# Where in SBUF the operands of TensorE begin: unused blocks between the buffers

## The chip, the cores and the metric

The kernel runs on all eight cores of one Trainium2 chip; no core talks to another. Each core writes 128 of the 1024 tokens: core c gets the tokens up to the end of its own chunk, padded in front with zeros, and all cores run the same program. The metric is the device time of the slowest core in microseconds; before the change it is 732.77, the median of three runs (732.44 to 733.59).

## The reference, cut to what matters

One Mamba-2 style layer and one feed-forward layer over 1024 tokens of width 512:

```python
h = x * rsqrt(mean(x*x) + eps) * norm_w
proj = einsum('bsd,od->bso', h, in_proj_w)        # 8192 gate, 8192 hidden, 1024 B, 1024 C, 128 dt
hid, B, C = split(silu(causal_conv(hBC, conv_w, conv_b)))      # 4 taps
dt = softplus(dt + dt_bias); A = -exp(A_log)
# chunks of 128 tokens: the part inside a chunk, plus what earlier chunks leave in the state
y = Y_diag + Y_off + Dp * hid                     # from C, B, decays and hid * dt, 128 heads of 64
y = groupnorm(y * silu(gate)) * gnorm_w           # 8 groups of 1024 channels
x = layernorm(x + (x + einsum('bsd,od->bso', y, out_proj_w)))
x = layernorm(x + down(silu(gate_ffn(x)) * up(x)))             # weights int32 with scales, 1376 wide
```

All matrices are float32. The kernel gets close to that precision from TensorE by splitting most factors into a high part, rounded to the fp32r type, and a low part (value minus high part), and by adding three products: high x high, high x low, low x high.

## The kernel before, in words

The normalised tokens are turned once and stay in SBUF as `h_hi` and `h_lo`, four blocks of 128 features x 1024 tokens. Sums and differences of token blocks for a Strassen-like scheme (seven products instead of eight for a pair of channel tiles and two token halves) lie in `t_hi` and `t_lo`.

The main loop goes over 72 tiles of 128 projected channels (8 groups of one B tile and eight hidden tiles). Twelve are projected plainly (`project`), sixty in 30 pairs by `product_1` to `product_7`. In each of these matmuls the weights are the stationary operand (128 columns, `w_hi`, `w_lo`, `s_lo`) and the tokens the moving one (512 columns). A projected tile goes through four taps of the convolution on ScalarE and VectorE, then `turn` transposes it in eight blocks of 128 x 128 with `ident` as the moving operand. Hidden tiles are weighted and split into `hs_hi`, `hs_lo`. Between the products TensorE does smaller jobs in an order written out by hand (`MISC_JOBS` and the calls of the tensor block): `prefix` (stationary: C x B of a chunk, `cb_hi`, `cb_lo`; moving: 256 columns of `hs_hi`, `hs_lo`), `project_gate` (stationary: tokens of the own chunk in `h_hi`, `h_lo`; moving: 256 columns of `g_hi`, `g_lo`, in two pieces of 128), `within_chunk` (stationary `decay`, moving 64 columns of `hid_dt`), `project_c` (stationary `w_c`, moving 132 columns of `h_own`), `turn_y` (`ident` against `y`) and `out_proj` (stationary: `y_hi`, `y_lo`; moving: 512 columns of output weights, `wo_hi`, `wo_lo`). Behind the last tile comes the feed-forward part (`ffn_up`, `ffn_down`) in plain fp32.

In `out_proj` the output weights of the last two of 16 halves, and the transposed y of the last but one, lie in other buffers (`w_hi`, `w_lo`, `s_lo`; `last_y_hi` in `conv`), since those are free by then. The high parts are rounded by ScalarE and the low parts subtracted by GpSimd. Weights are loaded by DMAs of SyncE, 256 KB each, in a fixed order.

`sb(name, shape, dtype)` gives each buffer the next free bytes of every partition, in the order of the calls. Buffers opened in an `ExitStack` of their own that is closed at once share their bytes with what follows. The blocks ahead of `h_own` (`h_hi`, `h_lo`, `t_hi`, `t_lo`, `hs_hi`, `hs_lo`, `f_raw`, `decay`, `y`, `hid_dt`) all have sizes that are multiples of 512 bytes. `h_own` has 4 x 132 words of 4 bytes, 2112 bytes, which is 4 x 512 + 64. `par` has 8 x 58 words, 1856 bytes, which is 3 x 512 + 320. The sizes of the others up to `ones` are multiples of 512 bytes.

In the trace a matmul of the code that takes plain fp32 shows as two instructions (22 of L3372 for 11 calls of `ffn_down`), one in fp32r and a transpose as one. Line 2671 is the matmul in `three_passes` (used by `project`, `project_gate`, `prefix`), 2717 the one in `product`, 2837 the transpose in `turn`, 2887 to 2889 are `out_proj`, 3372 is `ffn_down`.

Of the kernel before, what the change touches and what calls it, by code (L numbers as in the profile page):

```python
# [25 lines left out]
P = 128  # L26
# [105 lines left out]
def build(nc, x, valid, norm_w, in_w, params, dt_bias, a_log, d_heads, out_w, w_ffn, s_ffn, s_down, out):  # L132
    cs_rows = nc.dram_tensor("cs_rows", (HEADS, P), F32).ap()

    with ExitStack() as ctx:  # L135
        def sb(name, shape, dt=F32, where=ctx):
            return where.enter_context(nc.sbuf_tensor(name, shape, dt))
# [36 lines left out]
        hid_dt = sb("hid_dt", [P, 2, HALF_CH])  # L174

        h_own = sb("h_own", [P, K_TILES, C_COLS])
        landing = ExitStack()
        w_raw = sb("w_raw", [P, 2, 2 * K_TILES * P], F32, landing)
        s_raw = sb("s_raw", [P, 2, 4 * QUARTER], F32, landing)
# [11 lines left out]
        g_raw = sb("g_raw", [P, 4, K_TILES, P], F32, arriving)  # L191
        arriving.close()
        g_lo = sb("g_lo", [P, 4, K_TILES, P], F32R)
        coming = ExitStack()
        wo_raw = sb("wo_raw", [P, WO_SLOTS, D_MODEL], F32, coming)
        coming.close()
        wo_lo = sb("wo_lo", [P, WO_SLOTS, D_MODEL], F32R)
        wo_hi = sb("wo_hi", [P, WO_SLOTS, D_MODEL], F32R)
        last = ExitStack()
        sb("under_last_y", [P, (N_TILES - 1) % CONV_SLOTS * TOKENS], F32, last)  # L200
        last_y_hi = sb("last_y_hi", [P, 4 * P], F32R, last)
# [5 lines left out]
        a_tok = sb("a_tok", [P, CHUNKS, HEADS], F32, sums)  # L207
        to_end = sb("to_end", [P, PRE, HEADS], F32, sums)
        sums.close()
        cb_hi = sb("cb_hi", [P, 2, PRE, P], F32R)  # L210
        cb_lo = sb("cb_lo", [P, 2, PRE, P], F32R)
        cb = sb("cb", [P, 2, P])
# [1 line left out]
        d_row = sb("d_row", [P, HEADS])  # L214
        gate = sb("gate", [P, 2, 512])
        sq = sb("sq", [P, 512], BF16)
        y_hi = sb("y_hi", [P, 4, P], F32R)
        y_lo = sb("y_lo", [P, 4, P], F32R)
        out_half = sb("out_half", [P, D_MODEL])
# [3224 lines left out]
```

## Time and profile before

| what | value |
|---|---|
| median of 3 runs | 732.77 us (732.44 to 733.59) |
| the profiled execution, its own time | 732.99 us |
| its span, slowest core (0) | 731.3 us; all cores 727.2 to 731.3 |
| granted TensorE clock, core 0 | 0.994 of 2.4 GHz |
| TensorE matmul / weight load busy | 709.6 us (97%) / 606.6 us (83%) |
| VectorE, ScalarE, GpSimd busy | 567.6, 558.7, 584.0 us (78, 76, 80%) |
| DMA | 75.70 MB, queue q1 35.2% of 16 engines' time |

The span is from the first to the last instruction; what lies around it is 732.99 - 731.3 = 1.7 us. Matmuls are pipelined: the duration of one overlaps the next, so what a matmul costs is read from the distance between two starts, and "busy" says only that there was always one in flight.

### The profile page before, as it was taken

What the parts mean: (1) busy time and instruction counts of PE and PEld (TensorE: products, weight loads), DVE (VectorE), ACT (ScalarE), POOL (GpSimd) and SP (SyncE); (2) the same over time, 40 slices, a digit from 0 to 9 for tenths busy, and PEclk for the clock granted to TensorE, in tenths of its full rate; (3) what the DMA queues carried; (4) which work ended last, traced back from release to release, by engine and by line L of the source; (5) the groups of instructions that cost most, each with busy time, mean ns of one, the idle gap of its engine ahead of it and who ended that gap; (6) DMA issues with size and microseconds to landing.
All of it is one profiled execution on the core that took longest, in us unless ns stands there. A gap on an engine that the chain in (4) does not pass through costs nothing. (4 is left out here: it accounts for less than half of the span.)

```text
span 731.3 us, 12002 instructions; the slowest of 8 cores (727.2 to 731.3 us)
## 1 busy us (share of the span) xinstructions
PE 709.6 (97%) x4178; PEld 606.6 (83%) x4178; DVE 567.6 (78%) x901; ACT 558.7 (76%) x888; POOL 584.0 (80%) x416
## 2 busy tenths in 40 slices
PE   7999999999999999999999999999999999999997
PEld 6778888878888788878888888888888888888885
DVE  2696775878877887889877887889878887878743
ACT  5876887888867788888858788798868888779441
POOL 2379999979995899979888899989699899858600
PEclk8999999999999999999999999999999999999999
DMA  7323215161415425151433414242322423313930
GB/s 235 117 76 98 66 40 159 37 166 44 122 49 125 114 55 152 46 165 43 130 61 119 135 48 145 50 152 57 132 87 87 117 87 103 98 59 97 339 113 16
DMA packets 36573, 75.70 MB, mean 104 GB/s; under 512 B 4512, under 2 KB 5024, under 8 KB 36512
## 3 DMA queue, kind: packets, MB, share of 16 engines
q1 hardware_dynamic: 36512, 74.92, 35.2%
q8 instruction: 34, 0.56, 0.3%
q14 instruction: 27, 0.22, 0.1%
HBM read 74.57 MB, written 0.33 MB: 102 GB/s over the span
## 5 line engine op out<-in xcount | busy, mean ns | idle before, releaser
L2079 DVE SCALAR_TENSOR_TENSOR conv<-proj,par,conv 128x1023 f32<-128x1023 f32 (+2 forms) x216 | 275.5, 1281 | 44.6 <-ACT conv L1276 39.3
L780 POOL TENSOR_TENSOR hs_lo<-hs_f,hs_hi 128x896 fp32r<-128x896 f32 x63 | 133.7, 2125 | 25.4 <-DVE decay L2185 13.3
L1276 ACT ACTIVATE conv<-proj,par 128x1024 f32<-128x1024 f32 x72 | 86.8, 1205 | 50.8 <-PE proj L2717 46.6
L2717 PE MATMUL proj<-h_hi,w_hi 128*128 128x512 f32 x240 | 97.7, 407 | 3.9 <-POOL s_lo L736 2.3
L2151 DVE TENSOR_TENSOR hs_f<-turn,weight 128x512 f32<-128x512 f32 (+1 forms) x128 | 73.6, 617 | 29.3 <-PE turn L2837 28.6
L2717 PE MATMUL proj<-h_lo,w_hi 128*128 128x512 f32 x240 | 94.8, 395 | 0.0
L1282 ACT ACTIVATE conv<-conv 128x1024 f32<-128x1024 f32 x72 | 76.0, 1055 | 12.4 <-DVE conv L2079 12.0
L790 POOL TENSOR_TENSOR g_lo<-g_raw,g_hi 128x512 fp32r<-128x512 f32 x64 | 81.5, 1302 | 3.5 <-DVE decay L2185 3.5
L736 POOL TENSOR_TENSOR s_lo<-s_raw,w_hi 128x1024 fp32r<-128x1024 f32 x30 | 72.3, 2412 | 5.8 <-ACT w_hi L1200 5.7
L2717 PE MATMUL proj<-t_hi,w_hi 128*128 128x512 f32 x180 | 75.4, 419 | 1.3 <-ACT proj L1221 1.1
L808 POOL TENSOR_TENSOR wo_lo<-wo_raw,wo_hi 128x512 fp32r<-128x512 f32 x56 | 71.3, 1303 | 0.0
L2717 PE MATMUL proj<-t_hi,s_lo 128*128 128x512 f32 x180 | 71.2, 395 | 0.0
L2717 PE MATMUL proj<-h_hi,w_lo 128*128 128x512 f32 x180 | 71.1, 395 | 0.0
L2717 PE MATMUL proj<-t_lo,w_hi 128*128 128x512 f32 x180 | 71.1, 395 | 0.0
L2837 PEld LDWEIGHTS turn<-ident,conv 128*128 128x128 f32 x512 | 59.4, 141 | 10.7 <-ACT conv L1282 2.3
L2837 PE MATMUL turn<-ident,conv 128*128 128x128 f32 x512 | 66.4, 273 | 1.4 <-DVE hid_dt L2157 0.7
L1311 ACT ACTIVATE hs_hi<-hs_f 128x896 fp32r<-128x896 f32 x64 | 60.4, 945 | 3.5 <-DVE hid_dt L2157 3.5
L2671 PE MATMUL misc<-hs_hi,cb_hi 128*128 128x256 f32 x224 | 62.8, 280 | 0.2 <-issue 0.2
L2671 PE MATMUL misc<-hs_lo,cb_hi 128*128 128x256 f32 x224 | 62.2, 278 | 0.0
L2671 PE MATMUL misc<-hs_hi,cb_lo 128*128 128x256 f32 x224 | 62.1, 277 | 0.0
L732 POOL TENSOR_TENSOR w_lo<-w_raw,w_hi 128x768 fp32r<-128x768 f32 x30 | 55.4, 1848 | 3.5 <-DVE decay L2185 2.3
L2717 PEld LDWEIGHTS proj<-h_hi,w_hi 128*128 128x128 f32 x240 | 45.1, 188 | 14.7 <-issue 4.3
(230 smaller groups left out, 1856.3 us busy)
## 6 DMA issues: line engine op xcount, KB each, us to landing
w_raw<-in_w SPq DMA_DIRECT2D x72, 256.0 KB, 3.8
g_raw<-in_w SPq DMA_DIRECT2D x64, 256.0 KB, 4.4
wo_raw<-out_w SPq DMA_DIRECT2D x56, 256.0 KB, 4.4
f_raw<-w_ffn SPq DMA_DIRECT2D x11, 768.0 KB, 16.6
decay<-cs_rows SPq DMA_DIRECT2D x16, 512.0 KB, 5.2
xs<-x SPq DMA_DIRECT2D x4, 512.0 KB, 7.4
w_c<-in_w SPq DMA_DIRECT2D x8, 256.0 KB, 2.7
s_raw<-out_w SPq DMA_DIRECT2D x4, 256.0 KB, 3.1
```

What stands on the lines that cost most here:

```text
L736: nc.gpsimd.tensor_tensor(s_lo[:, j % 2, :], s_raw[:, j % 2, :], w_hi[:, j % 2, 768:].bitcast(F32), ALU.subtract).then_inc(wlo_ready, 1)
L780: nc.gpsimd.tensor_tensor(hs_lo[:, p % 2, :, part], hs_f[:, p % 2, :, part], hs_hi[:, p % 2, :, part].bitcast(F32), ALU.subtract).then_inc ...
L790: nc.gpsimd.tensor_tensor(flat(g_lo[:, q, :, :]), flat(g_raw[:, q, :, :]), flat(g_hi[:, q, :, :]).bitcast(F32), ALU.subtract).then_inc(glo ...
L808: nc.gpsimd.tensor_tensor(lo, out_raw(t)[0], hi.bitcast(F32), ALU.subtract).then_inc(wolo_ready, 1)
L1276: nc.scalar.activation(conv[:, k % CONV_SLOTS, :], proj[bank_of(k)][:, :], ACT.Identity, scale=tap_col(g, ct, TAPS - 1), bias=bias_col(g, ...
L1282: nc.scalar.activation(ct, ct, ACT.Silu).then_inc(silu_ready, 1)
L1311: nc.scalar.activation(hs_hi[:, p % 2, :, part], hs_f[:, p % 2, :, part], ACT.Copy).then_inc(hshi_ready, 1)
L2079: nc.vector.scalar_tensor_tensor(dst[:, back:], src[:, 0:TOKENS - back], tap_col(g, ct, TAPS - 1 - back), dst[:, back:], ALU.mult, ALU.add)\
L2151: nc.vector.tensor_tensor(per_head(hs_f[:, p % 2, c0:c1, m % 2 * P:m % 2 * P + P], True), src, wt, ALU.mult)
L2671: ins = nc.tensor.matmul(out_ap, lhs[a](i), rhs[b](i), start=j == 0, stop=j == len(products) - 1)
L2717: ins = nc.tensor.matmul(dst, (quarter_hi, quarter_lo)[a](j, n, i), tokens[b](i), start=start and i + a + b == 0, stop=i + a == 2, skip_gr ...
L2837: ins = nc.tensor.transpose(dst, chunk, ident[:, :])
```

## The change

Five blocks that nothing reads or writes are put between the buffers. Nothing else changes: the same instructions, waits, shapes and order.

```diff
         h_own = sb("h_own", [P, K_TILES, C_COLS])
+        sb("under_w_raw", [P, 48])
         landing = ExitStack()
         w_raw = sb("w_raw", [P, 2, 2 * K_TILES * P], F32, landing)
...
         g_lo = sb("g_lo", [P, 4, K_TILES, P], F32R)
+        sb("under_wo_raw", [P, 64])
         coming = ExitStack()
         wo_raw = sb("wo_raw", [P, WO_SLOTS, D_MODEL], F32, coming)
...
         wo_hi = sb("wo_hi", [P, WO_SLOTS, D_MODEL], F32R)
+        sb("under_conv", [P, 16])
         last = ExitStack()
...
         sums.close()
+        sb("under_cb_hi", [P, 48])
         cb_hi = sb("cb_hi", [P, 2, PRE, P], F32R)
...
         sq = sb("sq", [P, 512], BF16)
+        sb("under_y_hi", [P, 64])
         y_hi = sb("y_hi", [P, 4, P], F32R)
```

In bytes of each partition the blocks are 192, 256, 64, 192 and 256, together 960. Measured from the start of `h_hi` and taken modulo 512 (called the phase below), the buffers begin at:

| buffers | before | after |
|---|---|---|
| `h_hi` to `h_own` (tokens, `t_*`, `hs_*`, `f_raw`, `decay`, `y`, `hid_dt`) | 0 | 0 |
| `w_*`, `s_*`, `w_c`, `g_*` | 64 | 256 |
| `wo_raw`, `wo_lo`, `wo_hi` | 64 | 0 |
| `conv`, `last_y_*`, `c_feat`, `a_tok`, `to_end` | 64 | 64 |
| `cb_hi`, `cb_lo`, `cb`, `ecs`, `d_row`, `gate`, `sq` | 64 | 256 |
| `y_hi`, `y_lo`, `out_half`, `acc`, `weight`, `par` | 64 | 0 |
| `cs`, `csT`, `ident`, `tri`, `below`, `ones`, `cols` | 384 | 320 |

## Rows read from the trace of the kernel before

**Rows 1.** The page: span, busy time of each engine, clock by 40 slices.
```profile
span 731.3 us, 12002 instructions; the slowest of 8 cores (727.2 to 731.3 us)
PE 709.6 (97%) x4178; PEld 606.6 (83%) x4178; DVE 567.6 (78%) x901; ACT 558.7 (76%) x888; POOL 584.0 (80%) x416
PEclk8999999999999999999999999999999999999999
```

**Rows 2.** Waits of TensorE, longest in total first: total us, times, longest.
```profile
PE turn L2690 <- DVE xs L2039: 4.4, 2, 3.6
PE proj L2717 <- POOL s_lo L736: 2.3, 4, 1.2
```

**Rows 3.** Busy time by stretch, 60 to 680 us (columns PE, PEld, DVE, ACT, POOL, clock, DMA).
```profile
60.00:680.00 620.00, 611.69 (x3631) 527.25 (x3629) 504.10 (x792) 497.86 (x771) 545.97 (x372) 1.00 0.34 97
```

**Rows 4.** Timeline of TensorE, a pair's products: start us, duration us, line.
```profile
401.05 0.39 PE L2717 MATMUL proj<-h_hi,w_hi 128*128 128x512 f32 x1
...
403.85 0.27 PE L2837 MATMUL turn<-ident,conv 128*128 128x128 f32 x1
```

**Rows 5.** Timeline of TensorE, one output projection of 12 matmuls and what follows.
```profile
404.95 0.39 PE L2888 MATMUL misc<-wo_lo,y_hi 128*128 128x512 f32 x1
...
406.11 0.39 PE L2887 MATMUL misc<-wo_hi,y_hi 128*128 128x512 f32 x1
...
407.47 0.39 PE L2717 MATMUL proj<-t_hi,w_hi 128*128 128x512 f32 x1
```

**Rows 6.** Groups by line and shape: count, busy us, mean ns of one.
```profile
L2717 PE MATMUL proj<-h_lo,w_hi 128*128 128x512 f32 x240 | 94.8, 395 | 0.0
L2888 PE MATMUL misc<-wo_lo,y_hi 128*128 128x512 f32 x56 | 21.9, 391 | 0.0
L2887 PE MATMUL proj<-w_hi,y_hi 128*128 128x512 f32 x3 | 1.2, 389 | 0.0
```

**Rows 7.** Busy time by stretch (columns as in rows 3), and two starts inside the first.
```profile
393.03:394.43 1.40, 1.40 (x8) 1.12 (x7) 1.08 (x6) 1.40 (x4) 1.40 (x1) 1.00 0.00 0
405.18:407.47 2.29, 2.29 (x11) 1.88 (x10) 1.45 (x4) 2.29 (x3) 2.13 (x3) 1.00 0.00 0
...
393.73 0.39 PE L2717 MATMUL proj<-h_hi,w_hi 128*128 128x512 f32 x1
...
394.43 0.28 PE L2671 MATMUL misc<-g_hi,h_hi 128*128 128x256 f32 x1
```

**Rows 8.** Timeline of TensorE, within one prefix and within one gate projection.
```profile
399.12 0.28 PE L2671 MATMUL misc<-hs_lo,cb_hi 128*128 128x256 f32 x1
...
395.49 0.28 PE L2671 MATMUL misc<-g_hi,h_hi 128*128 128x256 f32 x1
```

**Rows 9.** Timeline of TensorE: transposes, and two plain fp32 instructions of 512 columns.
```profile
403.85 0.93 PE L2837 MATMUL turn<-ident,conv 128*128 128x128 f32 x7
721.23 1.02 PE L3372 MATMUL misc<-f_raw,conv 128*128 128x512 f32 x2
```

**Rows 10.** Groups by line and shape: 256 columns, transposes, small products.
```profile
L2671 PE MATMUL misc<-hs_lo,cb_hi 128*128 128x256 f32 x224 | 62.2, 278 | 0.0
L2671 PE MATMUL misc<-g_hi,h_lo 128*128 128x256 f32 x128 | 35.8, 280 | 0.0
L2837 PE MATMUL turn<-ident,conv 128*128 128x128 f32 x512 | 66.4, 273 | 1.4 <-DVE hid_dt L2157 0.7 <-ACT conv L1282 0.6
L2808 PE MATMUL misc<-h_own,w_c 128*128 128x132 f32 x64 | 8.5, 276 | 0.0
L3372 PE MATMUL misc<-f_raw,conv 128*128 128x512 f32 x22 | 11.3, 598 | 0.0
```

**Rows 11.** Groups of GpSimd by shape: mixed phases of the operands, and equal ones.
```profile
L797 POOL TENSOR_TENSOR y<-y,gate 128x512 f32<-128x512 f32 x15 | 19.6, 1306 | 10.9 <-DVE y L2210 10.9
L808 POOL TENSOR_TENSOR wo_lo<-wo_raw,wo_hi 128x512 fp32r<-128x512 f32 x56 | 71.3, 1303 | 0.0
```

**Rows 12.** DMA issues: KB each, median us from issue to landing.
```profile
w_raw<-in_w SPq DMA_DIRECT2D x72, 256.0 KB, 3.8
```

## The prediction

> **What bounds the kernel now.** I read the page first [rows 1]. TensorE has a matmul in flight for 97% of the span, at full clock in 39 of 40 slices, and the other three compute engines are at 76 to 80%. The second view is the waits of TensorE [rows 2]: the longest, 4.4 us, belongs to the first microseconds of the kernel, and the next, on GpSimd's low parts, is 2.3 us over four times. The third is the busy time of the main loop, 60 to 680 us [rows 3]: TensorE 611.7 of 620 us, GpSimd as the next one 546.0, or 88%. So the end of the kernel is set by how fast TensorE takes its own instructions, not by anything that it waits for. Since the change moves addresses alone, the question is whether the distance between two starts of matmuls (the pitch) depends on addresses.
>
> The fourth view, the timeline, says that something of this kind exists. Twelve fp32r matmuls of 512 columns in a pair's products start from 401.05 to 403.85 us [rows 4]: 2.80 / 12 = 0.2333 us each. Inside an output projection the same form takes (406.11 - 404.95) / 5 = 0.2320 us at first and (407.47 - 406.11) / 6 = 0.2267 us from then on [rows 5]. Shape, type, clock and the weight load beside it are the same. What differs is the phase (the table in the section on the change): in the products the moving tokens are at 0 and the stationary weights at 64, in the output projection both are at 64. It holds over the kernel, by durations: a duration is the pitch plus 0.162 us (0.395 and 0.233 in the one, 0.389 and 0.227 in the other). The products and plain projections have means of 395 ns, the output projections 391, and the late ones that follow one another, where TensorE is long settled, 389 [rows 6]. Nor is it the DMAs or the engines beside it: from 393.03 to 394.43 us, with no DMA at work and the others no busier than in the fast stretch, three product pitches still make (394.43 - 393.73) / 3 = 0.2333 us [rows 7].
>
> A second pair of cases, with 256 columns, has the two phases the other way round. In `prefix` (moving 0, stationary 64) 17 pitches from 399.12 to 401.05 us make 0.1135 us each; in `project_gate` (moving 64, stationary 0, two pieces) 9 pitches from 394.43 to 395.49 make 0.1178 us [rows 4, 7, 8].
>
> **How I read this.** TensorE reads two streams of a partition at once, the moving operand and the weights of the next matmul. If they meet in one part of the memory, one of them waits. With both at the same phase the streams settle after some five matmuls into a step without loss, 0.2267 us; with the weights 64 bytes ahead they do not, and each matmul loses 6.6 ns, which at 4 bytes a column and 2.4 GHz is the time of 63 bytes. A distance of 0 and one of 64 bytes are all that the trace shows for this form. Half of 512 is the farthest from both, and if the memory repeats after 256 bytes or less it is the same as 0, the good case. This is the reason for a gain, and it is an extrapolation.
>
> **The change part by part.**
>
> *Projection weights, 64 to 256.* The instructions concerned are L2717 with 240 + 240 + 4 x 180 + 60 = 1260 and L2671 with 104 + 104 + 96 + 8 = 312 matmuls of 512 columns, 1572 together, 1572 x 0.2333 = 367 us or half the span. If they come to the settled step: 1572 x 6.6 ns = 10.4 us. If they behave as the output projections do over their whole length, whose runs of 12 pay the settling each time: 395 - 391 = 4 ns, 6.3 us. I take the middle, 8.3 us, since the runs of products are as short (other jobs stand between them) but nobody knows whether a distance of 256 needs the settling. On the other side, the step could go up: in the trace the highest pitches of these products alternate around 0.236 us, 2.7 ns more, +4.2 us; and it could fall to that of plain fp32 with 512 columns, below as a rival. All of this lies on the path.
>
> *Gate weights, 64 to 256, against tokens at 0.* 16 halves x 24 = 384 matmuls. If the 4.3 ns between 0.1178 and 0.1135 go away, 1.7 us; if they belong to the two pieces of the moving operand, nothing. Upwards, another 4.3 ns, +1.7 us. I take the gain, as the shapes are otherwise the same size.
>
> *C x B, 64 to 256, against hidden tokens at 0.* 32 pairs x 21 = 672 matmuls, at 0.1135 us, the step of 256 columns that corresponds to 0.2267 for 512. So I expect nothing. If they take the gate's step, 672 x 4.3 ns = +2.9 us; the lower end is the transposes' (0.93 - 0.273) / 6 = 0.110 us [rows 9, 10], -2.4 us.
>
> *Output weights and y, both 64 to 0.* 16 x 12 = 192 matmuls, still with one phase for both; nothing. The ends are the products' step, +6.6 ns x 192 = 1.3 us, and the settled one throughout, 4 x 192 = 0.8 us less. In the last output projections the weights stand in `w_hi` at 256 with y at 0: 24 of the 192, too few to matter.
>
> *Transposes: `ident` 384 to 320 against `conv`, which stays at 64.* 620 instructions (512 of the tiles, 64 of y, 44 at both ends). They start 0.110 us apart in `turn` [rows 9], as short as the shortest things that TensorE does here, and 192 bytes lie between the two streams (64 against 384), 256 after; nothing; the ends are those of the small fp32 products, whose durations are 276 against 273 ns [rows 10]: 3 x 620 = 1.9 us either way. `project_c` (64 instructions) and the feed-forward (f_raw and y at 0, `conv` at 64) hold at most 64 x 3 ns = 0.2 us.
>
> *Other engines.* GpSimd takes 1303 ns for 512 elements with all operands at one phase and 1306 with `y` at 0 and `gate` at 64 [rows 11], and it has 12% of its time in the loop free. VectorE and ScalarE change in the same way and have still more room. The loads of 256 KB land in 3.8 us [rows 12] and were issued whole tiles ahead; if their cover were gone, it would show as waits of ScalarE on DMA. Zero for all of it, up to +1 us.
>
> Sum: -8.3 - 1.7 = -10.0 us of TensorE's own time. Not all arrives. With TensorE 1.5% faster, the others' share in the loop rises to about 90% for GpSimd, and the waits of [rows 2] grow; I take off an eighth, 1.2 us (ends: nothing, and a third, 3.3 us). That leaves -8.8 us. Against the profiled execution's own 732.99 us (span 731.3 plus 1.7 around it) this is 724.2; that execution is 0.2 above the median of the runs, so 724.0 us.
>
> A rule of the Trainium skill speaks against any gain. The page "TensorE: Matmul & The Clock Gate", section "Step-by-step: what each phase is for", has it that TensorE reads the two operands through two independent ports and that loading the next weights takes no bandwidth from the running matmul. By it the time would stay at 732.8. The trace disagrees in that two loops of one form differ by 6.6 ns, though it doesn't show that the address is why; this is the third rival.
>
> **The rivals.**
>
> 1. *The step falls to that of an undisturbed stream.* Two plain fp32 instructions of 512 columns take 1.02 us with 0.598 for the last, so 0.42 us between them [rows 9, 10]; if each passes its columns twice (estimated: 2 x 512 / 2.4 GHz is 0.427), 512 columns cost 0.213 to 0.216 us. At 0.215 the 1572 lose 18 ns each, 28 us, with gate and prefix at the transposes' 0.110 us another 3.1 + 2.4. Of 34 us a third is given back, as GpSimd would be at 93%: 711 us. For it: 0.2267 is still 6% above 512 columns at full clock. Against: even the settled output projection and the prefix have just this 17/16 of the pure column time (544 of 512 cycles, 272 of 256), at two different distances, which looks like a cost of fp32r itself.
> The page named above gives a gap of 216 ns for 512 columns at full clock (section "Back-to-back issue gap"); by that the result would be this rival's.
>
> 2. *Half a period off is a bad place (slower).* If the two reads meet where they are 256 apart, because the weight stream runs ahead or behind by about half of what repeats, the products go to the 0.236 us that they already show every second time (+4.2 us), `prefix` takes the gate's 0.1178 (+2.9), and the output projection, no longer near the weights' phase at its ends, nothing. That is 740 us. It decides from about 1 ns more per matmul of 512 columns (+1.6 us). For it: the gate, with its phase 64 the other way, is the slower of the 256-column cases, so distance alone does not help. Against: the same phase, which is the same place under a period of 256, is the best row in the trace.
>
> 3. *Nothing.* The difference of 6.6 ns comes from something other than the phase, such as the upper part of the addresses or the kind of job. Then 732.8 us, within 0.5. For it: the two loops take the same order of high and low parts, but from other buffers, and nobody has moved one of them alone. Against: `prefix` goes through the same function, in the same order, as the plain projections, and is at the low step.
>
> **How the numbers follow.** Forecast (gain of 4 to 12 us, 720.5 to 729) 0.48; rival 1 0.12; rival 2 0.19; rival 3 0.15; the remaining 0.06 is a smaller gain of 0.5 to 4 us. Faster by over 0.2% (1.5 us, about what a measurement of this kernel can tell from no change): 0.48 + 0.12 + 0.06 = 0.66. Within 0.2%: 0.15. Slower: 0.19. The forecast alone would have 720.5 to 729. The range that leaves 2 in 10 out reaches past the forecast into both neighbours: down to 713, which leaves out most of rival 1, and up to 739, which leaves out the worse half of rival 2.
>
> **What would show each step.** In the timeline of the changed kernel twelve product matmuls should take 2.72 to 2.76 us instead of 2.80, and the groups of 512-column products should have a mean duration of 389 to 391 ns instead of 395. The gate's group should fall from 280 to about 276 ns, the prefix stay at 278 [rows 10], the output projections stay at 391, transposes at 273. TensorE's busy time should fall by nearly as much as the span; if it falls by much more, the gain went into waits, most likely on GpSimd's `s_lo` and `hs_lo`. A mean of 395 for the products means rival 3, 398 or more rival 2, 378 rival 1. The forecast is wrong in its root if the products' step does not move.

## The result, and the profile after

The changed kernel takes 730.8 us in the median of 8 runs (729.3 to 732.8); beside it the kernel before took 733.4. The ratio is 0.9968, with an interval of 0.9954 to 0.9981: 2.3 us faster, where the prediction's sum has 8.8. Twelve later runs gave 0.9975 [0.9963, 0.9987]. Executions in which the cores of a die were granted a lower clock, up to 810 us here, are left out of the ratios. The sign is settled, and so is the miss: the gain is a quarter of the one forecast.

The page of the changed kernel, and its busy time from 60 to 680 us (columns as in [rows 3]):
```profile
span 729.5 us, 12002 instructions; the slowest of 8 cores (722.8 to 729.5 us)
PE 707.2 (97%) x4178; PEld 611.0 (84%) x4178; DVE 566.3 (78%) x901; ACT 558.0 (76%) x888; POOL 584.3 (80%) x416
...
60.00:680.00 620.00, 611.50 (x3649) 533.06 (x3648) 505.15 (x793) 498.73 (x775) 549.17 (x374) 1.00 0.31 97
```
To see: TensorE is busy for 97% as before [rows 1, 3]. The stretch holds 3649 starts in place of 3631, so the loop got through a little more work in the same time, and nothing else stands out. GpSimd's instructions keep their size: 549.17 / 374 = 1.468 us each, 545.97 / 372 = 1.468 before. VectorE's largest group has a mean of 1281 ns in both pages.

The groups by line and shape (count, busy us, mean ns) that answer to [rows 6, 10]:
```profile
L2722 PE MATMUL proj<-h_lo,w_hi 128*128 128x512 f32 x240 | 93.9, 391 | 0.0
L2676 PE MATMUL misc<-hs_lo,cb_hi 128*128 128x256 f32 x224 | 63.3, 283 | 0.0
L2676 PE MATMUL misc<-g_hi,h_lo 128*128 128x256 f32 x128 | 36.2, 283 | 0.0
L2893 PE MATMUL misc<-wo_lo,y_hi 128*128 128x512 f32 x56 | 21.9, 390 | 0.0
L2842 PE MATMUL turn<-ident,conv 128*128 128x128 f32 x512 | 66.4, 273 | 1.4 <-DVE hid_dt L2162 0.7 <-ACT conv L1287 0.6
```
The products fell from 395 to 391 ns, the upper end of the 389 to 391 forecast. The prefix rose from 278 to 283 ns and the gate from 280 to 283, where 278 and 276 were forecast. Output projections and transposes hold.

The timeline of TensorE says the same in starts (start us, duration us, line). The distance between two starts is the pitch; the pitch that a row of equal matmuls comes to is called its step: seven settled pitches, the whole gate of one half, a prefix, and the twelve products of a pair behind it.
```profile
388.00 0.39 PE L2722 MATMUL proj<-t_lo,w_hi 128*128 128x512 f32 x1
...
389.58 0.39 PE L2722 MATMUL proj<-h_hi,w_lo 128*128 128x512 f32 x1
...
394.14 0.28 PE L2676 MATMUL misc<-g_hi,h_hi 128*128 128x256 f32 x1
...
397.02 0.40 PE L2722 MATMUL proj<-h_hi,w_hi 128*128 128x512 f32 x1
...
398.40 0.28 PE L2676 MATMUL misc<-hs_hi,cb_hi 128*128 128x256 f32 x1
...
400.92 0.40 PE L2722 MATMUL proj<-h_hi,w_hi 128*128 128x512 f32 x1
...
403.67 0.71 PE L2842 MATMUL turn<-ident,conv 128*128 128x128 f32 x5
```
Settled products: (389.58 - 388.00) / 7 = 0.226 us, against 0.2333 in [rows 4]. The twelve behind the prefix: 403.67 - 400.92 = 2.75 us, against 2.80. But the prefix has 21 in 2.52 us, 0.1200 each where [rows 4, 8] have 0.1135, and the gate 24 in 2.88 us, also 0.1200, where they have 0.1178.

**Own time and waits.** Below, the starts of all matmuls of a trace are added up. A pitch over a bound (0.345 us for 512 columns, 0.225 for 256) is counted as the usual pitch of its kind plus a wait; the sum without the waits is TensorE's own time. The sums are mine, not a view of the profile; each is a mean over the 8 cores of one profiled execution (a second one of the changed kernel had 695.6 in place of 695.7), and its two parts sum to the time from the first matmul to the last.

| us | own | waits | proj x1572 | prefix x672 | gate x384 |
|---|---|---|---|---|---|
| before | 698.9 | 23.2 | 238.7 ns | 115.7 | 118.2 |
| after | 695.7 | 23.1 | 234.6 | 120.5 | 119.9 |

The products: 1572 x 4.1 ns = -6.4 us. The prefix: 672 x 4.8 = +3.2. The gate: 384 x 1.7 = +0.65. Output projections (235.8 to 234.1 ns) and transposes (101.9 to 101.4) give -0.3 each. Together -3.2 us, of which -2.3 arrived. Two questions are left: why 256 columns went the other way, and what a microsecond of TensorE is worth here.

### The profile page after: what moved, and what is told of

The parts are those of the page before. It is cut to its first block and busy times, and to the rows that moved or that the text cites. A ratio compares the mean times of both kernels' runs of the same rounds, so it can differ in the third digit from the quotient of the medians.

```text
span 729.5 us, 12002 instructions; the slowest of 8 cores (722.8 to 729.5 us)
## 1 busy us (share of the span) xinstructions
PE 707.2 (97%) x4178; PEld 611.0 (84%) x4178; DVE 566.3 (78%) x901; ACT 558.0 (76%) x888; POOL 584.3 (80%) x416
## 5 line engine op out<-in xcount | busy, mean ns | idle before, releaser
L2084 DVE SCALAR_TENSOR_TENSOR conv<-proj,par,conv 128x1023 f32<-128x1023 f32 (+2 forms) x216 | 275.4, 1281 | 44.5 <-ACT conv L1281 39.2
```

Source lines behind the costliest of these rows:

```text
L2084: nc.vector.scalar_tensor_tensor(dst[:, back:], src[:, 0:TOKENS - back], tap_col(g, ct, TAPS - 1 - back), dst[:, back:], ALU.mult, ALU.add)\
```

## The experiments

**TensorE alone, by distance.** A kernel of its own issues series of 36 fp32r matmuls, one source line each, in the order of high and low parts of `three_passes`. Only the start of the weights, of the moving operand or of both differs.
```
for o in (0, 8, 16, ..., 120):      # written out, 4 bytes a step of 1
    matmul(ps, s[:, o + t*128 : ...], m[:, t*512 : ... + 512])
for o in (0, 8, 16, ..., 120):      # the same with 256 columns, whole and in two pieces
```


> A kernel that computes nothing of the reference: TensorE alone runs 56 series of 36 fp32r matmuls, high and low parts in the order of the projections, from buffers that hold the same kinds of data, and only the start of the stationary or the moving operand differs between series. Series 1 to 16 have 512 columns with the stationary operand 0, 32, 64, ... 480 bytes ahead of the moving one modulo 512, series 17 to 32 the same with 256 columns, 33 to 48 with 256 columns in two pieces of 128; then both operands shifted alike, and the moving one shifted alone. Theory (the two reads of TensorE meet, and what counts is the distance modulo 512 and the length of the moving operand): distances of 0, 64 and 256 bytes repeat the steps of the real kernels, that is 227, 233 and 227 ns for 512 columns once settled, and 113 ns at 64 and 120 at 256 for 256 columns; other distances have steps of their own; shifting both alike changes nothing. Rival (the step goes with the kind of job or with what surrounds it in the real kernel): all 16 series of one shape have one step, within 1 ns. A second rival: the start of the moving operand alone decides, so the first 16 series are alike and the shifted ones differ.

Timeline of TensorE: the first instruction of a series and of the next. L86 is 512 columns with the weights 64 bytes ahead, L92 256 bytes ahead; L100 is 256 columns at 0, L102 at 64.
```profile
35.81 0.40 PE L86 MATMUL ps<-m_hi,s_hi 128*128 128x512 f32 x1
44.21 0.39 PE L87 MATMUL ps<-m_hi,s_hi 128*128 128x512 f32 x1
...
86.03 0.39 PE L92 MATMUL ps<-m_hi,s_hi 128*128 128x512 f32 x1
94.20 0.39 PE L93 MATMUL ps<-m_hi,s_hi 128*128 128x512 f32 x1
...
152.81 0.28 PE L100 MATMUL ps<-m_hi,s_hi 128*128 128x256 f32 x1
157.12 0.28 PE L101 MATMUL ps<-m_hi,s_hi 128*128 128x256 f32 x1
...
161.38 0.28 PE L102 MATMUL ps<-m_hi,s_hi 128*128 128x256 f32 x1
165.62 0.28 PE L103 MATMUL ps<-m_hi,s_hi 128*128 128x256 f32 x1
```
8.40 / 36 = 233.3 ns at 64 bytes, 8.17 / 36 = 226.9 at 256; with 256 columns 4.31 / 36 = 119.7 at 0 and 4.24 / 36 = 117.8 at 64. All series, settled steps in ns:

| weights ahead, bytes | 0 | 32 | 64 | 96 | 128 | 160 | 192 | 224 |
|---|---|---|---|---|---|---|---|---|
| 512 columns | 226.7 | 233.3 | 233.3 | 234.4 | 232.5 | 233.3 | 228.9 | 233.2 |
| 256 columns | 120.0 | 118.4 | 117.8 | 117.2 | 118.6 | 120.0 | 117.8 | 117.8 |

From 256 to 480 bytes every value repeats to within 0.2 ns. Both operands shifted by 64 or 256 bytes: 226.7 and 120.0, as unshifted. Two pieces of 128 columns: as 256 whole. So the addresses do it, by their distance and not by where both lie, with a period of 256 bytes; the move from 64 to 256 is a move to 0. And the distance of 0, the best for 512 columns, is with 160 the worst for 256. The expectation missed one of its steps: it had 113 ns for 256 columns at 64, and 117.8 came. One series, with the moving operand at 256 and the weights at 64, which is 64 ahead modulo 256, took 113.3 ns with 256 columns, the step of [rows 4, 8]: at one distance there are two steady steps.

**C x B alone back to its old place.** All of the change but `cb_hi` and `cb_lo`, which stand at 64 again, and with them the small buffers up to `sq` (`cb`, `ecs`, `d_row`, `gate`).
```
-        sb("under_cb_hi", [P, 48])
...
-        sb("under_y_hi", [P, 64])
+        sb("under_y_hi", [P, 112])
```


> The changed kernel, but C x B (and with it gate and ecs) begins at phase 64 again, as before the change; all others stay where the change put them. Theory (the missing gain is in the prefix, whose step rose from 113.4 to 120.0 ns for 256 columns): the prefix's mean duration returns from 284 to 278 ns, 672 x 5.5 to 6.6 ns = 3.7 to 4.4 us of TensorE's time, and the time falls to 727 us (ratio to the kernel before 0.991 to 0.993). Rival (the gain of the projections was eaten by waits on other engines, whatever the prefix does): the prefix gets short but the time stays at 730 to 731 us (ratio 0.996 to 0.997), with longer waits of TensorE.

**C x B alone moved**, with the same small buffers, in the kernel before.
```
+        sb("under_cb_hi", [P, 48])
...
+        sb("under_y_hi", [P, 80])
```


> The kernel before with one part of the change alone: C x B (with cb, ecs, d_row, gate, sq) begins at phase 256, all others where they were. Theory: 3.7 to 4.4 us slower than the kernel before (ratio 1.004 to 1.006), the prefix at 283 to 284 ns, the projections still at 395. Rival (waits cover it): the ratio is 1.000 to 1.002 although the prefix takes 284 ns.

**Projection weights alone moved**, in the kernel before. The second block brings the gate's weights and all behind them back to 64.
```
+        sb("under_w_raw", [P, 48])
...
+        sb("under_g_hi", [P, 80])
```


> The kernel before with one part of the change alone: the projection weights (w_raw to w_c) begin at phase 256, the gate's weights and all others at 64 as before. Theory: the products go from 395 to 391 ns (233.3 to a settled 226.7), the prefix stays at 278, and 1572 x 4.1 ns = 6.4 us of TensorE's time are saved, of which at least 5 arrive: 727 to 728.5 us (ratio 0.991 to 0.994). Rival (waits on GpSimd and VectorE give most back): ratio 0.996 or more, TensorE's waits 3 us or more longer than the 15 of the kernel before.

The three, timed together (the columns proj, prefix and gate are mean pitches in ns, as above):

| kernel | ratio [95%] | own us | waits us | proj | prefix | gate |
|---|---|---|---|---|---|---|
| C x B back | 0.9970 [0.9951, 0.9989] | 693.9 | 24.9 | 234.7 ns | 117.5 | 119.9 |
| C x B alone | 1.0004 [0.9981, 1.0026] | 701.2 | 20.7 | 238.6 | 120.2 | 118.1 |
| weights alone | 0.9980 [0.9964, 0.9997] | 694.1 | 26.4 | 235.0 | 117.2 | 117.9 |

The parts do to TensorE's steps what the scan says of the direction: the weights take 3.7 ns off the products, C x B adds 4.5 ns to the prefix. But the prefix does not come back to 115.7 when C x B is back at 64; it stops at 117.5. And the time does not follow: all three theories missed it, and in all three kernels the rival's value came. C x B alone costs TensorE 2.3 us and the kernel nothing measurable. The weights alone give TensorE 4.8 us and the kernel 1.5; 3.2 us went into waits. Waits of TensorE (total us, times, longest) with the weights alone, to be held against the second line of [rows 2]:
```profile
PE proj L2719 <- POOL s_lo L738: 5.4, 8, 1.9
PE proj L2719 <- ACT proj L1223: 2.9, 6, 1.6
```

**Why one distance has two steps.** The same series of 256 columns, each behind a series of 512 at distance 0, one at 64, and small plain ones.
```
512 columns at 0   ; 256 columns at o        # o = 0, 16, 32, ... bytes
512 columns at 64  ; 256 columns at o
ones @ ones        ; 256 columns at o
```


> TensorE alone, nothing of the reference: series of 24 fp32r matmuls of 256 columns with the stationary operand 0, 16, 32, ... 240 bytes ahead, each distance three times: right behind 24 matmuls of 512 columns at distance 0, behind 24 of 512 columns at distance 64, and behind 6 plain fp32 products; at the end 512 columns at 0 to 240 bytes in steps of 16. Theory (some distances have two steady steps, and the matmuls ahead choose): at 64 bytes the series behind 512 columns at distance 64 goes to 113.3 ns and the one behind the settled 512 columns at distance 0 stays at 117.8; at 0 bytes it is 120.0 whatever came before. Rival (the step of a series is set by its own distance alone): all three series of a distance have one step. For 512 columns the distances of 0 and 192 bytes stay the only ones under 230 ns unless a finer distance shows another.

At 64 bytes the step was 117.8 ns behind all three, so the expectation of 113.3 behind the series at 64 missed. That series had ended in pitches that alternate between 231 and 236 ns. In the eight cores of the traces of before, 190 of 256 prefixes run at 113 ns and 66 at 118; with the weights alone moved, 102 and 154. Where products stand just ahead of a prefix, last pitches of 234, 233, 233 or 236, 231, 236 go with 113; 231, 236, 231 and the settled 227 go with 118. So the next kernel varies what stands just ahead.
```
512 columns at 64, n = 22, 23, 24, 25 of them ; 21 of 256 columns at 64
512 columns at 0,  n = 22, 23, 24, 25 of them ; 21 of 256 columns at 64
```


> TensorE alone, nothing of the reference. First part: 21 fp32r matmuls of 256 columns with the stationary operand 64 bytes ahead, behind 22, 23, 24 and 25 matmuls of 512 columns at 64 bytes, then behind as many at 0 bytes, each time after six plain fp32 products. Second part: 12 matmuls of 512 columns at 0, 16 or 240 bytes, then 21 of 256 columns at 0 to 240 bytes in steps of 16, then 12 of 512 again. Theory (the state that the matmuls of 512 columns leave decides between the two steps of the 256-column ones; in the traces of the real kernels a pitch of 231, 236, 231 ns ahead of a prefix leads to 118 and one of 236, 231, 236 or 234, 233, 233 to 113): behind 512 columns at 64 bytes an even and an odd count lead to different steps, 117.8 and 113.3, and behind settled ones at 0 bytes all four lead to 117.8. Rival (in this kernel the step of a distance is always the same, and the 113 of the real prefix comes from its other addresses): all eight series make 117.8. The second part has no forecast; it is to show which pair of distances gives TensorE the least time for projections and prefix together.

Timeline of TensorE: 21 matmuls of 256 columns at 64 bytes, behind 23 at 64 (L89) and behind 23 at 0 (L101), each with the line that follows, and on core 0 behind 22 at 64 (L86).
```profile
34.65 0.28 PE L89 MATMUL ps<-m_hi,s_hi 128*128 128x256 f32 x1
37.05 1.50 PE L90 MATMUL ps<-ones 128*128 128x128 f32 x12
...
71.37 0.28 PE L101 MATMUL ps<-m_hi,s_hi 128*128 128x256 f32 x1
73.84 1.50 PE L102 MATMUL ps<-ones 128*128 128x128 f32 x12
...
25.59 0.28 PE L86 MATMUL ps<-m_hi,s_hi 128*128 128x256 f32 x1
28.07 1.50 PE L87 MATMUL ps<-ones 128*128 128x128 f32 x12
```
2.40 us against 2.47 for the same 21 instructions on the same addresses. Behind 512 columns at 0, all four series settle at 117.8 ns on all eight cores. Behind 512 columns at 64 it is 113.3 ns in 29 of 32 cases; behind 22 of them the cores 0, 1 and 4 settle at 117.8 (2.48 us on core 0). So history decides, and not by an odd or even count, as the theory had it. What goes with the step are the last pitches: on those three cores they are 231, 236, 231 ns, and so they are, to 1 ns, on all eight cores of the TensorE-alone kernel ahead of this one, where 117.8 came; in the 29 cases they are 236, 231, 236 or 234, 233, 233. This is at least part of why moving the weights alone slows the prefix: products that have settled at their good step leave a state in which the prefix at 64 takes 117.8. The 102 prefixes that still run at 113 there stand mostly behind products that had not settled.

**A distance that might serve both.** In further pairs 256 columns at 64 settled at 113.3 ns behind 512 at a distance of 240. There 24 of 512 columns had settled at 226.7 ns, though the twelve just ahead of that series ran at about 228.5. So the projection weights stand at 240 in place of 256, all else at 64 as before, the gate's weights too.
```
+        sb("under_w_raw", [P, 44])
...
+        sb("under_g_hi", [P, 84])
```


> The kernel before with the projection weights at phase 240 and all else at 64, as before. The series of TensorE alone say: 512 columns at 240 bytes settle at 226.7 ns and leave a state from which 256 columns at 64 bytes go to 113.3 to 114 (prefix) and at 192 bytes to 113.4 (the gate's distance, tokens at 0 against weights at 64). Theory: TensorE's own time is 1572 x 4.1 = 6.4 us less in the projections, 384 x 4.4 = 1.7 in the gate, about nothing in the prefix, together 8 us less than before and 5 less than in the changed kernel; of this between a third and all arrives: 725.5 to 730 us, ratio 0.990 to 0.996. Rival (only the changed kernel's 3 us of TensorE's time can be had, what is saved beyond goes into waits): ratio 0.996 to 0.998, TensorE's waits 4 us or more above the changed kernel's.

Ratio 0.9992 [0.9978, 1.0006]; own time 696.4, waits 22.4; products 235.2 ns, prefix 118.8, gate 120.2, output projections 237.5. The forecasts from the scans for prefix and gate missed, by 5 to 7 ns, and with them the time, for which 0.990 to 0.996 was expected. The changed kernel itself, timed beside it:

> The changed kernel itself, for its ratio on the same chip as the others: 0.9968 as before, within 0.002.

0.9975 [0.9963, 0.9987], own 695.6, waits 23.7.

**What GpSimd holds.** `gate_lo` makes 8 columns only of the low parts of the gate's weights, and the gate projection reads the high parts twice; GpSimd's 64 subtractions of 512 columns (1302 ns each, 81.5 us) take 204 ns each, 11.6 us, and TensorE's instructions stay the same in count and shape. The second kernel has the weights moved besides.
```
-  tensor_tensor(flat(g_lo[:, q, :, :]), flat(g_raw[:, q, :, :]), ...)
+  tensor_tensor(g_lo[:, q, 0, 0:8], g_raw[:, q, 0, 0:8], ...)
...
-  ... [lambda t, q=q: g_hi[...], lambda t, q=q: g_lo[:, q:q + 2, t, :]]
+  ... [lambda t, q=q: g_hi[...], lambda t, q=q: g_hi[:, q:q + 2, t, :]]
```


> The kernel before with little work for GpSimd: the low parts of the gate's weights are computed for 8 of 512 columns and TensorE takes the high parts in their place, so that the gate lacks its low part of the weights while TensorE has the same matmuls at the same phases. GpSimd loses about 64 x 1.0 us of its 584. It is the base for the run with the moved weights. Theory (waits on GpSimd make the give-back): TensorE's waits on the low parts go away and the time falls by 2 to 5 us against the kernel before (ratio 0.993 to 0.997). Rival (GpSimd does not matter): ratio 0.999 to 1.001.

> The same lightened kernel with the projection weights at phase 256 and all else at 64. TensorE's own time is 4.7 us shorter, as in the run with only the weights moved. Theory (there the waits on GpSimd gave back two thirds): now 4 us or more arrive, that is a ratio at least 0.0055 below that of the lightened kernel with the weights at 64. Rival (the give-back has another cause, or the saving on TensorE is not what counts): the two lightened kernels differ by 0.001 to 0.003, as the full ones do.

The kernel before, lightened: 0.9974 [0.9960, 0.9987], own time 698.2 in place of 698.9. So 0.0026 x 733 = 1.9 us come with less work for GpSimd, inside the 2 to 5 expected at its lower end, on a kernel whose TensorE is busy for 97% either way. With the weights moved as well: 0.9939 [0.9919, 0.9960], own 694.0; 4.2 us of own time bring 2.1 by the medians (730.95 and 728.82), 2.6 by the ratios. The two ratios differ by 0.0035, between the theory's 0.0055 and the rival's 0.001 to 0.003, and their intervals decide for neither.

**More of GpSimd away.** `split_out_lo` too works on 8 columns only, and the output projection reads the high part of the weights twice. One kernel with the addresses of before, one with the projection weights at 240, and, later, the one with C x B back. The first edit stands in all three as well, and none of them computes the full result.
```
-  tensor_tensor(lo, out_raw(t)[0], hi, SUB)
+  tensor_tensor(lo[:, 0:8], out_raw(t)[0][:, 0:8], hi[:, 0:8], SUB)
...
-  matmul(dst, y_high, w_low)
+  matmul(dst, y_high, w_high)
```


> The kernel before with GpSimd freed further: of the low parts of the gate's weights and of the output weights 8 columns of 512 are computed and TensorE takes the high parts in their place, so the result lacks both low parts while TensorE has as many matmuls at the same phases. GpSimd loses 128 x 1.0 us. It is the base for the next run. If GpSimd alone made the loop's waits: a ratio of 0.985 to 0.99, as the 13 us of waits in the loop mostly go; if the waits are spread over ScalarE and VectorE: 0.995 to 0.998, as with the gate's part alone (0.9974).

> The same freed kernel with the projection weights at phase 240. Theory (with GpSimd out of the way TensorE's saving arrives whole): its ratio is at least 0.009 below that of the freed kernel with the weights at 64, 7 of the 8 us. Rival (half of what TensorE saves turns into waits on ScalarE and VectorE in any case): the two differ by 0.004 to 0.006.

> The variant of the changed kernel with C x B at phase 64 and GpSimd freed as before: of the low parts of the gate's and the output weights 8 of 512 columns are computed, and TensorE takes the high parts instead. TensorE's own time is 5 us below the freed kernel with the old layout (0.993). Theory (GpSimd holds the floor in the full kernel): here 3.5 to 5 us arrive, ratio 0.986 to 0.9885. Rival (the layouts give back half in any case): ratio 0.989 to 0.991.

| kernel | ratio [95%] | median us | own us | waits us |
|---|---|---|---|---|
| addresses of before | 0.9930 [0.9910, 0.9949] | 727.0 | 697.4 | 17.8 |
| weights at 240 | 0.9900 [0.9881, 0.9918] | 725.4 | 695.4 | 19.7 |
| weights at 256, C x B at 64 | 0.9899 [0.9885, 0.9912] | 725.2 | 693.0 | 20.4 |

The kernel with the addresses of before, 60 to 680 us, and the chain that ended last, by engine:
```profile
60.00:680.00 620.00, 612.85 (x3662) 531.31 (x3661) 499.90 (x802) 499.33 (x777) 413.92 (x374) 1.00 0.34 99
...
PE 71%; DVE 9%; issue 8%; ACT 7%; DMA 2%; POOL 1%; SPq 0%; POOLq 0%; ACTq 0%; DVEq 0%
```
With GpSimd down from 546 to 414 us of 620, the kernel is 5.1 us faster, with TensorE's own time 1.5 us shorter. Its ratio of 0.9930 lies between the two expectations. The kernel with the weights at 240 missed both of its own (0.009 or 0.004 to 0.006 below, 0.0030 came); of the 8 us of own time on which they rest only 2.0 were there.

The 5.1 us need not all come from GpSimd's own work. A group of VectorE got shorter without being changed. Here it is in the kernel before and in the freed kernel, on the slowest core of each:
```profile
L2185 DVE SCALAR_TENSOR_TENSOR decay<-decay,cb 128x1024 f32<-128x1024 f32 x16 | 29.3, 1830 | 8.5 <-ACT decay L1331 8.4
...
L2185 DVE SCALAR_TENSOR_TENSOR decay<-decay,cb 128x1024 f32<-128x1024 f32 x16 | 23.9, 1491 | 9.7 <-ACT decay L1331 9.7
```
That is 5.4 us less of VectorE, and 1322 ns each in the freed kernel with C x B back. How much of the gain comes by this way, and how much by GpSimd's own results being ready sooner, no run separates.

The chain, which the pages of before and after lose behind their last instructions, can be followed in the freed kernel with the addresses of before: 71% TensorE, and 16% still VectorE and ScalarE. Even then the 4.4 us that the addresses of the kernel with C x B back take off TensorE bring 1.9 by the medians, 2.3 by the ratios (the two were not timed together); the theory had 0.9860 to 0.9885 for it, and the value came at the rival's. The longest wait of TensorE in that kernel is now on ScalarE:
```profile
PE proj L2721 <- ACT proj L1225: 3.6, 7, 2.0
```

**TensorE's work alone, less.** The kernel before, but `prefix` computes two of its three products (it leaves out the low part of C x B times the high part of the hidden tokens): 224 matmuls less, everything else the same.
```
-  products = [(a, b, i) for i in range(n_k) for a, b in ((0, 0), (0, 1), (1, 0))]
+  products = [(a, b, i) for i in range(n_k) for a, b in ((0, 0), (0, 1), (1, 0))[:passes]]
...
-  three_passes(dst[:, 0:2 * P], [... cb ...], [... hs ...], PRE)
+  three_passes(dst[:, 0:2 * P], [... cb ...], [... hs ...], PRE, passes=2)
```


> The kernel before, in the old layout, whose prefix leaves out the third product (low part of C x B times high part of the hidden tokens): 224 matmuls of 256 columns fewer, 224 x 113.4 to 118 ns = 25 to 26 us less on TensorE, and the work of all other engines in full. Theory (other engines set a floor close under the time before): less than half of it arrives, 722 to 729 us, ratio 0.985 to 0.994, and TensorE's waits on low parts of GpSimd are the longest. Rival (TensorE's time arrives nearly whole, as the prediction assumed with seven eighths): 708 to 712 us, ratio 0.966 to 0.971.

1.0001 [0.9982, 1.0021]. Both expectations missed: the theory had 0.985 to 0.994, the rival 0.966 to 0.971. The trace is read on six cores, without 4 and 5 (granted clock 0.983 and 0.988). On those six the own time is 674.4 us, 24.5 less than before, and the waits are 46 in place of 23.2. The spans of the six have a mean of 727.8 us, those of the same cores before 729.3: if anything 1.5 of 24.5 us arrived. The clock does not hide the rest: its mean over the executions behind the ratio was 0.9936 against 0.9971 before, by which I estimate 0.0035 x 674 = 2.4 us. Core 2: waits, and the stretch of [rows 3].
```profile
PE proj L2717 <- POOL s_lo L736: 8.9, 8, 2.6
PE proj L2717 <- DVE conv L2079: 4.6, 9, 1.5
PE proj L2717 <- ACT proj L1221: 4.2, 9, 1.0
...
60.00:680.00 620.00, 593.82 (x3429) 504.97 (x3428) 506.52 (x795) 498.64 (x777) 548.05 (x374) 1.00 0.33 97
```
To see: TensorE's busy time in these 620 us is 18 us less than in [rows 3], while VectorE, ScalarE and GpSimd do in them what they did before (x795, x777, x374). The loop runs at the same pace; nearly every microsecond that TensorE saves in the prefix, it waits. All three of the others appear among the releasers. The run says this of the prefix's time; what a microsecond of the products is worth it doesn't show.

## Why the prediction was right and wrong

*The reading of the pitches, right.* That one form of matmul takes 0.2333 us in one place and 0.2267 in another because of where its operands lie was inferred from [rows 4, 5]. The scan shows it with nothing else changed, so rival 3 is out as a mechanism. The Trainium skill ("TensorE: Matmul & The Clock Gate", section "Step-by-step: what each phase is for") has it that loading the next weights takes no read bandwidth from the running matmul. The scan disagrees: between 226.7 and 233.3 ns only the distance of the two addresses differs. The extrapolation to 256 bytes held as well, in the way given as a possibility: the step repeats after 256. That the two reads meet in one part of the memory is still a picture; no run looks inside. Rival 2 had the harm in the wrong place, at half a period, though its term for the prefix, +2.9 us, is nearly what came. Rival 1 did not occur anywhere: 226.7 is the lowest step of 512 fp32r columns in any series.

*The size of the projections' term, off.* I took the middle, 8.3 us; 6.4 arrived, the lower end, which was worked out from the output projections. In the kernel a distance of 0 still needs its settling: behind the prefix the first four pitches take (401.85 - 400.92) / 4 = 0.2325 us, and only then 0.2267. Twelve take 2.75, inside the 2.72 to 2.76 forecast.
```profile
400.92 0.40 PE L2722 MATMUL proj<-h_hi,w_hi 128*128 128x512 f32 x1
...
401.85 0.39 PE L2722 MATMUL proj<-h_lo,w_hi 128*128 128x512 f32 x1
```

*The prefix and the gate, failed.* Forecast 0 and -1.7 us, measured +3.2 and +0.65; together 5.5 us of the miss in TensorE's own time, more than any other step. I carried the rule "equal phases are best" from 512 columns to 256 and read the gate's 4.3 ns as the price of its phase. The scan has the reverse: 120.0 at distance 0, and 117.8 both at 64 and at 192, where the gate stood before. The upper end for the prefix, +2.9, was there in the sum, as was the warning under rival 2 that distance alone does not explain the gate. What neither row could show is that 113.5 in [rows 4, 8] is a step that depends on what ran before. The sum of own time should have been -10.0 and was -3.2.

*Output projections and transposes, right* within 0.3 us each. The busy times of the other engines moved by 0.3 to 1.3 us, where nothing was forecast.

*The bound, failed, and it is the deeper fault.* "So the end of the kernel is set by how fast TensorE takes its own instructions, not by anything that it waits for" rested on 97% busy and short waits. An engine can be busy for 97% and have no part of a saved microsecond reach the end: 24.5 us taken off it left the time at 1.0001. The give-back of an eighth was therefore a number without a row. Measured, it is about 0.9 of 3.2 us in the changed kernel, 3.3 of 4.8 with the weights alone, 2.8 of 5.0 with C x B back, all of 24.5 in the last; each gain has an uncertainty of 1 to 1.5 us, so the shares are rough and their order isn't shown. Even with the full 10 us on TensorE, 724 was hardly in reach: two kernels that had 5 of them got 1.5 and 2.2. What the runs show in place of the bound: with less work for GpSimd the kernel gains 1.9 and 5.1 us, with 24.5 us less on TensorE's prefix nothing. That the four engines hold each other in a ring with few buffers fits this, but no run changes a buffer, so the ring is not shown.

A narrower reading fits too and was not tested. The two kernels in which only the prefix's time changed, by +3.0 and by -24.5 us, kept their time. The three whose products lost 5.8 to 6.4 us gained 1.5 to 2.3, whatever the prefix did. So the prefix's time may be worth nothing and the products' about a third. The kernel with 240, whose products lost 5.5 us, is at the edge of it: 1.6 us of gain at most.

*What stays open.* Why the changed kernel, with 3.2 us off TensorE, gains 2.3 and C x B back, with 5.0 off, gains the same: by the narrower reading they should, but the intervals allow a difference of 1 us either way, and no run is fine enough. Why weights at 240 (2.6 off) give 0.9992. Why about half is lost even with GpSimd freed, where ScalarE's and VectorE's share of the chain is 16% with the old addresses and 20% with C x B back. Why in the kernel with 240 no prefix runs at 113.3, when the series at 240 led to it. None of the versions that compute everything beat the changed kernel.

## What to carry to other kernels

Before an engine at 97% is called the bound, take work off it that nothing waits for, or a helper's work off another engine: here the first gave nothing and the second 0.3 to 0.7%, and the page of the profile showed neither. A layout effect read from one shape is to be measured for each shape in the loop before it is applied to all; a kernel of 36 matmuls to a line reads it to a fraction of a ns. In these runs fp32r matmuls of 512 columns were fastest with both operands at the same address modulo 256 bytes, and those of 256 columns slowest there, so one distance did not serve both; and since the step also depends on what ran just before, the kernel itself has to be measured after the scan.

## What was not expected of the hardware

- The step of fp32r matmuls depends on the distance between the two operands' addresses modulo 256 bytes, and a shift of both by 64 or 256 bytes changes nothing: 226.7 to 234.4 ns for 512 columns, 117.2 to 120.0 for 256, in steps of 32 bytes.
- Series of 24 with 512 columns are at their lowest, 226.7 ns, at 0, 16 and 240 bytes; at 0 the 256 columns take 120.0. At 16 and 240 this depends on the start: of series of 12 right behind small plain products, 104 of 128 ended at 233 to 234 ns at 16 bytes, and as many at about 228 at 240.
- The same 21 matmuls at the same addresses have two steady steps, 113.3 and 117.8 ns, and keep the one in which the matmuls ahead left them, even where only the last pitches ahead differ (231, 236, 231 or 236, 231, 236 ns).
- 16 instructions of VectorE (`decay`, 128 x 1024) went from 1830 to 1491 ns, with nothing in them changed, when GpSimd had less to do.
- The lowest steps are 17/16 of the columns at 2.4 GHz: 226.7 ns are 544 cycles for 512 columns, 113.3 are 272 for 256. No series went below it.
